# The inputs of twelve scans, first copied into PSUM by ScalarE

### Which function is being tuned?

```python
def _s5(x, ...):                        # once forward, once on the flipped sequence
    Lambda_bar = jnp.exp(Lam * Delta)
    B_bar = ((Lambda_bar - 1.0) / Lam_safe)[:, None] * B_tilde
    Bu = x.astype(jnp.complex64) @ B_bar.T
    La = jnp.broadcast_to(Lambda_bar[None, None, :], Bu.shape)
    _, xs = jax.lax.associative_scan(_bin_op, (La, Bu), axis=1)
    ys = jnp.real(xs @ C_tilde.T) + D * x
    return jax.nn.gelu(ys, approximate=False)
...
x = _layernorm(x + y_f + jnp.flip(y_b, axis=1))
x = _layernorm(x + einsum('bsi,oi->bso', x, w_ternary * scale))
```

### What was edited?

ScalarE gets a new operation for each of the twelve waiting scans: it copies the input from `v` into the two PSUM banks where the scan will work, and counts a semaphore up. VectorE waits for that semaphore, and then every scan reads and writes PSUM in place. The copy waits, as the scan did, for the rotation and for the states of the scan before.

```diff
+PUT_BACK = {q: n + 1 for n, q in enumerate(q for q, h in enumerate(HALVES) if h.scan and not live(q))}
...
+            def waiting_input(q):
+                s = HALVES[q].scan
+                n = NUMBER[s]
+                act.wait_ge(rotated, q if beside(q) else min(q + 1, NV))
+                if n:
+                    act.wait_ge(st_ready, n)
+                nc.scalar.activation(pu[:, scan_banks(q), ::-1, :], v[:, V_SLOT[s], :, :], ACT.Copy).then_inc(put_back, 1)
...
             for q in range(LEAD):                      # ScalarE, steps 0 to 9
...
                 if scan_of(q):
+                    if not live(q):
+                        waiting_input(q)
                     states_high(NUMBER[scan_of(q)])
                 if n is not None:
                     gelu(n, 1)
+                if q == LEAD - 1 and not live(LEAD):
+                    waiting_input(LEAD)
...
                 high(PAIRS[q + 1])                     # ScalarE, steps 10 to 31
                 states_high(n + 1)
+                if q == TAIL_AT or not live(q + 1):
+                    waiting_input(q + 1)
                 gelu(n, 1)
                 seeds(n + 1, 0)
                 final(PAIRS[q])
...
                     states_high(n + 1)                 # ScalarE, steps 32 to 34
+                if scan_of(q + 1):
+                    waiting_input(q + 1)
...
+                if not live(q):                        # VectorE, scan
+                    dve.wait_ge(put_back, PUT_BACK[q])
                 for k in range(2):
                     z = pu[:, scan_banks(q), 1 - k, :]
-                    xs = z if live(q) else v[:, V_SLOT[s], k, :]
                     if d == B_:
-                        z, xs = z[:, ::-1], xs[:, ::-1]
+                        z = z[:, ::-1]
                     init = 0.0 if begins else carry[:, d, b % 2, k:k + 1]
-                    op = V.tensor_tensor_scan(z, rho[:, d:d + 1].to_broadcast([P, T]), xs, init, ALU.mult, ALU.add)
+                    op = V.tensor_tensor_scan(z, rho[:, d:d + 1].to_broadcast([P, T]), z, init, ALU.mult, ALU.add)
```

More of the change, by code:

```diff
@@ L226, in build @@
         in_products, rotated = sem("in_products"), sem("rotated")
-        scanned, out_products = sem("scanned"), sem("out_products")
+        scanned, out_products, put_back = sem("scanned"), sem("out_products"), sem("put_back")
         st_ready, carried = sem("st_ready"), sem("carried")
```

### Where does the old version spend its time?

How to read it: one execution, slowest core, us unless ns; L and a number is a source line. 1 busy time by engine, 2 the same in 40 slices (tenths; PEclk the granted TensorE clock), 3 DMA queues, 4 the chain that set the end, 5 groups by cost and what they waited for, 6 DMA issues and landing times.

```text
span 562.7 us, 7038 instructions
## 1 busy us (share of the span) xinstructions
PE 521.2 (93%) x2316; PEld 415.5 (74%) x2316; DVE 467.3 (83%) x665; ACT 398.2 (71%) x635; POOL 447.6 (80%) x262
## 2 busy tenths in 40 slices
PE   2899999969999999999999999999999998788995
PEld 1677877748887888777887888787888886566773
DVE  8979999994879777997879777998779769986696
ACT  4554544667879778877878778777878777477762
POOL 7795985986879878797879889797879867789763
PEclk9899999999999999999999999999999999899998
DMA  6624433422534433343433433243443240531233
GB/s 224 224 77 149 142 112 120 133 91 76 180 120 149 150 113 117 114 144 112 162 139 131 156 126 112 110 152 113 153 147 112 75 149 2 186 113 38 76 112 112
DMA packets 20099, 70.70 MB, mean 126 GB/s; under 512 B 2400, under 2 KB 3424, under 8 KB 15712
## 3 DMA queue, kind: packets, MB, share of 16 engines
q1 hardware_dynamic: 20064, 70.27, 35.8%
HBM read 53.48 MB, written 16.78 MB: 125 GB/s over the span
## 4 chain that ended last, share of the span: by engine, by line
PE 61%; DVE 19%; POOL 9%; ACT 6%; issue 4%; DMA 0%; POOLq 0%; ACTq 0%; DVEq 0%
PE py L383 8%; PE py L375 8%; PE py L377 8%; PE pu L355 7%; PE pu L350 7%; PE pu L345 7%; PE pf L421 6%; PE pf L416 6%; PE pf L403 3%; DVE pu L973 3%; POOL rstd L780 2%; POOL st_lo L773 2%; DVE r_var L1031 2%; ACT res L612 1%; ACT g L569 1%
## 5 line engine op out<-in xcount | busy, mean ns | idle before, releaser
L375 PE MATMUL py<-st_hi,ct_hi 128*128 128x512 f32 x256 | 105.5, 412 | 9.3 <-ACT st_hi L532 5.8
L377 PE MATMUL py<-st_hi,ct_lo 128*128 128x512 f32 x256 | 102.4, 400 | 0.0
L569 ACT ACTIVATE g<-py 128x1024 f32<-128x1024 f32 x64 | 65.2, 1018 | 49.5 <-PE py L383 49.5
L800 POOL TENSOR_TENSOR g<-g 128x1024 f32<-128x1024 f32 x32 | 80.6, 2523 | 24.3 <-ACT g L569 24.2
L800 POOL TENSOR_TENSOR g<-g,x_b 128x1024 f32<-128x1024 f32 x32 | 78.9, 2465 | 20.9 <-ACT g L569 20.9
L773 POOL TENSOR_TENSOR st_lo<-st,st_hi 128x1024 fp32r<-128x1024 f32 x32 | 79.5, 2485 | 13.7 <-ACT st_hi L532 13.7
L787 POOL TENSOR_TENSOR s_lo<-g,s_hi 128x1024 fp32r<-128x1024 f32 x32 | 77.5, 2421 | 15.2 <-ACT s_hi L587 15.2
L548 ACT ACTIVATE py<-x_b,d_sb 128x512 f32<-128x512 f32 x128 | 83.4, 683 | 6.7 <-DMA x_b<-x_dram 0.9
L945 DVE TENSOR_TENSOR prod<-pu,tab 128x1024 f32<-128x1024 f32 x32 | 39.2, 1224 | 58.9 <-PE pu L355 57.8
L350 PE MATMUL pu<-x_hi,bt_lo 128*128 128x512 f32 x256 | 80.8, 397 | 4.9 <-POOL bt_lo L751 2.5
L345 PE MATMUL pu<-x_hi,bt_hi 128*128 128x512 f32 x256 | 81.4, 400 | 1.0 <-ACT x_hi L526 0.7
(11 more groups left out here) (134 smaller groups left out, 1009.2 us busy)
## 6 DMA issues: line engine op xcount, KB each, us to landing
x_b<-x_dram SPq DMA_DIRECT2D x32, 1024.0 KB, 5.0
x_a<-x_dram SPq DMA_DIRECT2D x32, 512.0 KB, 3.7
out_dram<-res SPq DMA_DIRECT2D x64, 256.0 KB, 2.0
g<-bt_dram SPq DMA_DIRECT2D x2, 512.0 KB, 5.8
g<-ct_dram SPq DMA_DIRECT2D x1, 1024.0 KB, 8.8
g<-wt_dram SPq DMA_DIRECT2D x1, 1024.0 KB, 8.5
par<-par_dram SPq DMA_DIRECT2D x1, 3.0 KB, 1.6
d_sb<-d_dram SPq DMA_DIRECT2D x1, 4.0 KB, 9.3
```

What stands on the lines that cost most here:

```text
L375: nc.tensor.matmul(py[:, k, :], ct_hi[:, 2 * d + c, P * h:P * h + P], st_hi[:, c, :], start=False, stop=False, skip_group_check=True)
L377: nc.tensor.matmul(py[:, k, :], ct_lo[:, 2 * d + c, P * h:P * h + P], st_hi[:, c, :], start=False, stop=False, skip_group_check=True)
L800: nc.gpsimd.tensor_tensor(total, total, other, ALU.add).then_inc(added, 1)
```

### What were the times without the change?

| what | value |
|---|---|
| median of 3 runs | 565.34 us (565.03 to 565.85) |
| profiled execution, its own time | 564.48 us |
| its span | 562.7 us |
| PE (TensorE matmul) busy | 521.2 us, 93% |
| DVE (VectorE) busy | 467.3 us, 83% |
| POOL (GpSimd) busy | 447.6 us, 80% |
| ACT (ScalarE) busy | 398.2 us, 71% |
| chain that ended last | PE 61%, DVE 19%, POOL 9%, ACT 6%, issue 4% |

### What was expected?

TensorE was taken to set the pace between steps 10 and 31, waiting at both ends on a chain through other engines; 565.3 + 4.3 + 1.4 - 1.3 gave about 569.7 us, range 566.8 to 572.0.

### What happened to the run time?

About level: a run takes 0.38% more time than it did.

The kernel became slower by a little: 567.30 us median (566.78 to 569.70, 17 runs) against 565.49 us for the kernel before (564.41 to 567.20, 17 runs), a ratio of 1.0038 with a 95% interval of 1.0026 to 1.0049. The profiled execution took 566.9 us, its span is 565.1 us against 562.7 us, so the two traces show +2.4 us. The 17 runs of the kernel after lie in two groups, nine from 566.78 to 567.30 us and eight from 568.00 to 569.70 us, and the profiled one (566.9 us) is of the lower group; what parts the groups is not shown.

The account below looks back on a forecast made before the run.

Parts of the forecast that it names:

- the three terms: Entry at step 9, +4.3 us; steps 13, 17, 21 and 25 together, +1.4 us; step 32, -1.3 us.
- this term: Entry into step 10: the copy for step 9 waits behind gelu and seeds on ScalarE, delaying the first transposes, +4.3 us.
- TensorE did pass the delay on: From step 10 on: TensorE, busy from there, passes on the +4.3 us from the entry.
- The steps between: Steps 13, 17, 21, 25: the copy goes ahead of the final scaling, about 0.35 us each, +1.4 us together.
- most of the twelve scans gain nothing: Waiting scans: an undisturbed pair out of `v` takes 2.5 us, as in PSUM; only steps 9 and 32 are slow.
- Behind the last visit: Step 32: the scan ends 4.3 us sooner, but `st_hi` stands behind seeds released by a DMA; only 1.3 us arrive.

### Why was the prediction right?

It said 569.7 us, slower, within 566.8 to 572.0; measured were 567.30 us against 565.49 us before. The direction and the main mechanism hold. The size holds less well: +4.4 us were forecast, +1.8 us were measured between the medians and +2.4 us between the two traces, and 567.30 us lies only 0.5 us above the lower end of the range. Two of the three terms were mis-sized.

**The main cause of the loss is the place of one copy in ScalarE's program.** The copy for the scan of step 9 stands behind a gelu that waits for TensorE; the scan starts at 117.62 us instead of 109.05, and the first transposes of the output part 4.26 us late. The prediction put this at +4.3 us, from the gelu's start, the seeds, a copy of 1.1 us (it measured 1.01) and the chain from scan to `st_hi`. It is shown by runs: with only this copy moved ahead of the gelu and the seeds, and all twelve kept, the kernel took 563.75 us, 0.9967 of the kernel before; with the copies of steps 9 and 10 alone it took 569.91 us, 1.0070.

**That this term came out to 0.1 us is in part luck.** A gelu that starts at 114.88 us, as in the kernel before, and 1.0 us of gelu, 1.3 us of seeds and 1.1 us of copy behind it put the scan near 118.3 us, and not near 117.5 as the prediction has it. The 117.5 was met because the gelu came 0.77 us sooner, at 114.11: with the scan held back, GpSimd's `st_lo` beside it took 2.40 us instead of 3.29, and TensorE's products behind it released the gelu earlier. The prediction names no such step. GpSimd's `st_lo` in the kernel before and then in the kernel after:

```profile
110.23 3.29 POOL L773 TENSOR_TENSOR st_lo<-st,st_hi 128x1024 fp32r<-128x1024 f32 x1
```

```profile
110.36 2.40 POOL L793 TENSOR_TENSOR st_lo<-st,st_hi 128x1024 fp32r<-128x1024 f32 x1
```

**TensorE did pass the delay on.** The prediction held that TensorE, busy from step 10 on, would not absorb it. The transposes are 3.95 us late at step 11 and 4.46 us at step 32.

**The steps between: +1.4 us forecast, between 0.2 and 0.5 us measured.** The prediction charged 0.35 us at each of four places where a live step meets a waiting one, since the copy goes ahead of the final scaling that releases the transposes. At steps 13, 17, 21 and 25 the lateness does grow by 0.2 to 0.3 us each, but 0.47 and 0.49 us come back at steps 18 and 26, which the prediction has at nothing. The step that failed is the sentence that "most of the twelve scans gain nothing" when a pair takes 2.5 us: it looked at the scan's own time and not at what ran beside it. The scan out of `v` held up GpSimd's small operations that make the scale and the shift for the final scaling. Around steps 20 and 21, the kernel before and then the kernel after:

```profile
297.45 1.65 POOL L780 TENSOR_TENSOR rstd<-var,minus_half 128x2 f32<-128x2 f32 x1 [1.28 <-DVE var L1018]
299.18 0.59 POOL L782 TENSOR_TENSOR shift<-neg_mean,rstd 128x2 f32<-128x2 f32 x1
```

```profile
301.42 0.70 POOL L800 TENSOR_TENSOR rstd<-var,minus_half 128x2 f32<-128x2 f32 x1 [1.29 <-DVE var L1039]
302.20 0.19 POOL L802 TENSOR_TENSOR shift<-neg_mean,rstd 128x2 f32<-128x2 f32 x1
...
300.70 1.01 ACT L547 ACTIVATE pu<-v 128x1024 f32<-128x1024 f32 x1
301.65 1.01 ACT L581 ACTIVATE g<-py 128x1024 f32<-128x1024 f32 x1
302.75 1.30 ACT L560 ACTIVATE py<-x_b,d_sb 128x512 f32<-128x512 f32 x2
303.99 1.43 ACT L624 ACTIVATE res<-pf,shift,rstd 128x512 f32<-128x512 f32 x2
```

From the start of the first of the two operations to the end of the second it took 2.3 us, and now 1.0 us, but here the final scaling (`res`) waits for ScalarE's own queue, and the copy in it costs 0.20 us. Where two waiting scans follow each other (steps 18 and 26) ScalarE stood idle for the shift for longer than the copy takes, so the earlier shift goes through. At step 18, the kernel before and then the kernel after:

```profile
249.97 1.65 POOL L780 TENSOR_TENSOR rstd<-var,minus_half 128x2 f32<-128x2 f32 x1 [0.29 <-DVE var L1018]
...
252.32 1.45 ACT L612 ACTIVATE res<-pf,shift,rstd 128x512 f32<-128x512 f32 x2 [1.34 <-POOL shift L782]
...
253.91 1.07 PE L403 MATMUL pf<-ident,r 128*128 128x128 f32 x8 [0.95 <-ACT res L612]
```

```profile
253.94 0.70 POOL L800 TENSOR_TENSOR rstd<-var,minus_half 128x2 f32<-128x2 f32 x1 [0.17 <-DVE var L1039]
...
256.31 1.43 ACT L624 ACTIVATE res<-pf,shift,rstd 128x512 f32<-128x512 f32 x2
...
257.88 1.06 PE L405 MATMUL pf<-ident,r 128*128 128x128 f32 x8 [0.48 <-ACT res L624]
```

TensorE waits 0.48 us there instead of 0.95. That the copies do both is shown by the other kernels. In the two that have the same copies from step 13 on (one with the copy of step 9 moved forward, one without those of steps 9 and 10) the lateness grows and falls at these six steps by the same amounts within 0.02 us; in the kernel with the copies of steps 9 and 10 alone it changes by no more than 0.01 us at any of them. Step 29, which the prediction leaves out, costs 0.63 us, the most of all; there `rstd` took 0.70 us in the kernel before already, so there was no slow shift to win back.

**Behind the last visit: 1.3 us forecast to come back, 2.06 measured.** The 1.33 us were right, and so was their limit: the scan ends 4.35 us sooner relative to its start, but `st_hi` stands behind seeds that wait for a DMA. What was missed is TensorE's clock. Before, it had been idle for 3.0 us when `st_hi` came, and worked off the next products at 0.43 us each (granted clock 0.58 in that stretch); after, idle for only 1.3 us, at 0.23 us each (1.00). These products ran at 0.23 us in all five kernels in which the wait there was 1.3 us or shorter. The length of a wait does not settle the clock, though: at the first products of step 32 TensorE had been idle for 2.56 us in the kernel after and for 2.55 us in the kernel with one copy for step 32 alone, and it ran them at 0.23 us each in the one (granted clock 1.00) and at 0.43 us each in the other (0.51). Nor does all that comes back need the copy: with the copies of steps 9 and 10 alone, the scan of step 32 reads `v`, took 4.66 us, and 1.7 us came back. What the copy of step 32 is worth by itself is read from the kernel that has it alone: 563.82 us, 1.1 to 3.2 us less than before.

The sum as the two traces show it: 4.26 + 0.20 - 2.06 = +2.4 us, the difference of the spans.

**The copy itself is no loss.** With the copies of steps 9 and 10 left out and the other ten kept, the kernel took 563.13 us, 0.9951 of the kernel before: what the change was made for is there, and the place of one instruction hid it. Most of it comes behind the last visit; in the stretch between steps 10 and 31 the copies cost a little.

### What carries over to other kernels?

When work moves to another engine, its price can be set by where it stands in that engine's program: look for the instruction ahead of it that waits longest, and put it before that one if its inputs are ready. An operation that takes its normal time can still hold up what runs beside it, so look at the small operations of the other engines next to it before calling a cheaper operand place worthless. And a wait in front of TensorE can cost more than its length, because the products behind it may run at the lower clock.

### What did the runs show of the hardware?

Scans out of SBUF and GpSimd's operations held each other up here; scans that read and write PSUM did not, though their decay and their carry still lie in SBUF. The scan (before, those out of `v`; after, all that read a carry) and GpSimd's `rstd`, over a whole execution (ns: least, median, most), first the kernel before, then the kernel after:

```profile
L973 DVE TENSOR_TENSOR_SCAN pu<-rho,carry,v x24: 1260/1292/3511, 109.0 to 504.8; 128x512 f32<-128x512 f32 x24
...
L780 POOL TENSOR_TENSOR rstd<-var,minus_half x32: 691/702/1652, 137.8 to 557.7; 128x2 f32<-128x2 f32 x32
```

```profile
L994 DVE TENSOR_TENSOR_SCAN pu<-rho,carry,pu x48: 1257/1270/1289, 55.1 to 507.1; 128x512 f32<-128x512 f32 x48
...
L800 POOL TENSOR_TENSOR rstd<-var,minus_half x32: 688/700/716, 141.8 to 560.1; 128x2 f32<-128x2 f32 x32
```

The slow ones of both operations are gone, while GpSimd's large operations still run at the same moments: at step 32 one of 2.40 us starts at 479.86, 0.01 us after the scan in PSUM, and neither is slowed. The Trainium skill, page "SBUF — State Buffer", section "SBUF: two separate sides", says that VectorE and GpSimd share a pair of ports under an exclusive lock, and that a VectorE operation with two inputs in SBUF is among those that take it, against a GpSimd operation that reads SBUF. The traces agree: the decay `rho` and `v` are two such inputs, with the data in a PSUM bank `rho` is the only one, and the scan's longest time fell from 3511 to 1289 ns.

How long TensorE stays at 1.2 GHz behind a long wait differed between executions: behind 9.64 us of idle time all eight products of step 10 ran at that level in one kernel and only about the first three in another, and the eight took 1.1 us longer in the first. So about a microsecond between two single executions of these kernels can come from this alone.
